# Second attention: the order of transposes, scores, batch maximum and last x2 rows in its first tiles

**Profiler page.** One profiled execution on the slowest core, in us unless ns is written; L12 is line 12 of the kernel. 1 busy time (PEld: TensorE's weight loads), 2 busy tenths in 40 slices (PEclk: granted clock), 3 DMA queues, 4 the chain that ended last, 5 costly groups with the idle time before them and its releaser, 6 DMA issues.

```text
span 185.2 us, 2969 instructions
## 1 busy us (share of the span) xinstructions
PE 151.8 (82%) x899; PEld 120.3 (65%) x899; DVE 133.9 (72%) x475; ACT 88.7 (48%) x229; POOL 84.7 (46%) x109
## 2 busy tenths in 40 slices
PE   0578699746357788989999888989999999999980
PEld 0325477622055556767888766789988797898870
DVE  3766876577978998728668999868487877664354
ACT  4324566365723224653663522325566866785220
POOL 2171672604924311101344241068848888867811
PEclk9999999996859999999999999999999999999997
DMA  4999990000330000000012210012343662134844
GB/s 107 304 262 339 375 350 10 2 0 0 113 113 0 7 0 0 0 0 26 6 57 58 60 28 0 0 25 50 41 107 58 159 142 33 14 32 36 140 115 113
DMA packets 17166, 15.19 MB, mean 82 GB/s; under 512 B 1948, under 2 KB 14768, under 8 KB 17024
## 3 DMA queue, kind: packets, MB, share of 16 engines
q1 hardware_dynamic: 14208, 13.31, 23.2%
q0 software_dynamic: 2944, 1.71, 7.9%
HBM read 12.03 MB, written 3.24 MB: 82 GB/s over the span
## 4 chain that ended last, share of the span: by engine, by line
PE 60%; DVE 26%; issue 6%; ACT 5%; DMA 1%; DVEq 0%; SPq 0%; ACTq 0%
PE bank L867 6%; PE bank L1221 6%; PE bank L1186 5%; PE bank L838 5%; PE bank L1192 4%; PE bank L1187 4%; PE bank L1137 4%; PE bank L891 3%; PE bank L1080 3%; PE bank L1198 3%; PE bank L844 3%; DVE h L1453 2%; PE bank L1213 2%; DVE nmax_a L1358 1%; PE bank L1118 1%
## 5 line engine op out<-in xcount | busy, mean ns | idle before, releaser
L570 POOL DMA_INDIRECT both_rows<-x,idx_s x14 | 22.4, 1601 | 4.7 <-issue 4.0
L1797 DVE TENSOR_TENSOR room<-bank,probsT 128x320 f32<-128x320 f32 x32 | 15.5, 490 | 12.2 <-ACT probsT L806 12.0
L1186 PE MATMUL bank<-xhl,whl 128*128 128x320 f32 x64 | 21.9, 351 | 1.0 <-ACT xhl L765 0.7
L806 ACT ACTIVATE probsT<-bank 128x320 f32<-128x320 f32 x32 | 13.9, 437 | 16.9 <-PE bank L1192 16.9
L1187 PE MATMUL bank<-xhl,whl 128*128 128x320 f32 x64 | 19.2, 308 | 0.0
L549 POOL DMA_INDIRECT keys<-z_rows,idx_g x11 | 11.2, 1022 | 12.5 <-DVE ws L1712 9.5
L844 PE MATMUL bank<-c 128*128 128x256 f32 x56 | 15.0, 415 | 0.0
L1192 PE MATMUL bank<-xhl,whl 128*128 128x320 f32 x64 | 14.4, 309 | 0.0
L1186 PEld LDWEIGHTS bank<-xhl,whl 128*128 128x128 f32 x64 | 12.0, 188 | 2.7 <-ACT xhl L765 1.0
L1187 PEld LDWEIGHTS bank<-xhl,whl 128*128 128x128 f32 x64 | 12.1, 189 | 0.4
L844 PEld LDWEIGHTS bank<-c 128*128 128x128 f32 x56 | 11.1, 208 | 1.5
(11 more groups left out here) (281 smaller groups left out, 391.5 us busy)
## 6 DMA issues: line engine op xcount, KB each, us to landing
w<-w_T SPq DMA_DIRECT2D x8, 512.0 KB, 3.9
w<-w_T SPq DMA_DIRECT2D x8, 256.0 KB, 8.6
keysT<-ctx_T SPq DMA_DIRECT2D x1, 1024.0 KB, 7.6
keys<-ctx_keys SPq DMA_DIRECT2D x1, 768.0 KB, 7.1
both_rows<-zero SPq DMA_DIRECT2D x8, 64.0 KB, 6.5
both_rows<-x_wt SPq DMA_DIRECT2D x4, 128.0 KB, 1.8
z_rows<-z_a SPq DMA_DIRECT2D x4, 128.0 KB, 2.0
tqc<-both_rows SPq DMA_DIRECT2D x1, 512.0 KB, 4.6
```

The costliest lines, as they stand in the source:

```text
L570: pool.indirect_dma_start(both_rows, bass.IndirectOffsetOnAxis(ap=idx, axis=0), rows, None, bounds_check=2 * TOK - 1, oob_is_err=False, co ...
L806: act.activation(silu[:, n % 2, :], bank[2 * (n % 2)][:, 0:CAP], ACT.Silu).then_inc(silu_e, 1)
L1186: pe.matmul(dst, whl[:, e % 2, 0, cols], xhl[:, e % 2, 0, :], start=True, stop=False)
L1797: dve.tensor_tensor(he[:, e % 2, c, :], bank[2 * (n % 2) + 1][:, 0:CAP], silu[:, n % 2, :], ALU.mult)\
```

**Old kernel.**

| what | value |
|---|---|
| median of 3 runs | 188.25 us |
| profiled execution | 187.05 us, span 185.2 us |
| TensorE matmuls busy | 151.8 us (82%) |
| VectorE busy | 133.9 us (72%) |
| ScalarE busy | 88.7 us (48%) |
| granted clock from 60.0 to 104.0 us | 1.00 |
| granted clock in the 10th to 12th of 40 slices (42 to 56 us) | 0.6, 0.8, 0.5 |
| own-part matmuls of one batch | 0.50 us for four |
| copy of an own-part column pair to `cb` | 0.21 us |

**Computes.**

```python
def _L1_xattn_ref(encoder_hc, decoder_hq, w_sim, b_sim, W_qv, b_qv):   # encoder_hc = layernorm(x2), decoder_hq = ctx
    w1, w2, w3 = (w_sim[:d], w_sim[d:2 * d], w_sim[2 * d:])
    Sim = (encoder_hc @ w1)[:, :, None] + (decoder_hq @ w2)[:, None, :] + jnp.einsum('bid,bjd->bij', encoder_hc * w3, decoder_hq) + b_sim[0]
    A = jax.nn.softmax(Sim, axis=2)
    hq_hat = jnp.einsum('bij,bjd->bid', A, decoder_hq)
    Batt = jax.nn.softmax(jnp.max(Sim, axis=2), axis=1)
    hc_bar = jnp.einsum('bi,bid->bd', Batt, encoder_hc)[:, None, :]
    hc_hat = jnp.broadcast_to(hc_bar, encoder_hc.shape)
    feats = jnp.concatenate([encoder_hc, hq_hat, encoder_hc * hq_hat, encoder_hc * hc_hat], axis=-1)
    return feats @ W_qv + b_qv
```

**Change tried.** In the first two steps of the loop the order on three engines is another. TensorE transposes the second tile's probabilities and makes the fourth tile's scores between the turn of the first batch's best scores and the spreading of its maximum, in the place of two filler matmuls (`keep_clock`). VectorE adds the batch maximum first, then takes the fourth tile's row maximum, and only then the last x2 rows. The last two tiles' rows are turned one step later (behind the fifth tile's scores), and the copy of the turned rows stands behind the fifth row maximum. The third batch's own part moves behind the values' matmuls. ScalarE follows: the second tile's copy ahead of the third exponential, the last batch's `guess_c` behind `take_lqT(2)`.

```diff
@@ ScalarE
             for i in range(NT + 5):
                 b, t = divmod(i, TPB)
-                if i < NT:
+                if i == 0 or 2 <= i < NT:
                     take_probsT("c", i)
+                if i == 0:
+                    take_probsT("c", 1)
                 if i + 2 < NT:
                     softmax_exp("c", i + 2)
-                if i == 0:
+                if i == 1:
+                    take_lqT(2)
                     guess_c(3)
-                if i in (1, 2):
-                    take_lqT(i + 1)
+                if i == 2:
+                    take_lqT(3)
@@ TensorE
-                if i < NT:
+                if i == 0 or 2 <= i < NT:
                     turn_probs("c", i)
-                if i + 2 < NT:
+                if i + 2 < NT and i != 1:
                     pe.wait_ge(lqT_ready, (i + 2) // TPB + 1)
                     scores("c", i + 2, lqT, keysT)
                 if i == 0:
                     turn_rows_c(2)
+                if i == 2:
+                    turn_rows_c(3)
...
-                if i in (1, 2):
-                    own_part(i + 1)
+                if i == 2:
+                    own_part(3)
                 if t == 0 and 1 <= b < NB + 1:
                     project(b - 1)
                 if i == 0:
-                    keep_clock(2, 4)
+                    turn_probs("c", 1)
+                    pe.wait_ge(lqT_ready, 2)
+                    scores("c", 3, lqT, keysT)
...
                 if i == 1:
-                    turn_rows_c(3)
+                    own_part(2)
@@ VectorE
-                if i == 2:
-                    take_zT("c", bank[5], 3)
...
-                if i + 2 < NT:
+                if i + 2 < NT and i != 1:
                     row_max("c", i + 2)
                 if i == 1:
                     normalise_c(3)
-                if i in (1, 2):
-                    take_own(i + 1, 1)
+                if i == 2:
+                    take_zT("c", bank[5], 3)
+                    take_own(3, 1)
...
-                if i == 0:
-                    take_x2(3)
                 if i < NT and t == 0:
                     dve.wait_ge(nMB_psum, b + 1)
                     dve.tensor_scalar(pm[:, i:i + TPB], mrow[:, i:i + TPB], SMALL[:, S_M + b:S_M + b + 1], None,
                                       ALU.add).then_inc(pm_ready, 1)
+                if i == 0:
+                    row_max("c", 3)
+                    take_x2(3)
...
+                if i == 1:
+                    take_own(2, 1)
```

**Estimate beforehand.** The prediction took TensorE to bound the kernel behind the change; the 1.1 us gained is spent in waiting on VectorE, so the sum is +0.15 us and the forecast 188.4 us, between 187.0 and 189.6.

**Outcome.** The edit cost 1.0% of the run time.

The changed kernel took 189.36 us (median of 20 runs, 187.84 to 191.21), the kernel before 187.16 us in 20 runs beside them (186.76 to 189.79). The ratio is 1.0104 with a 95% interval of 1.0082 to 1.0126: slower by about 1.95 us (0.0104 x 187.16). The ratio compares fast runs alone, without those over 1.5% above the fastest of their kernel; the medians of all runs lie 2.20 us apart.

The account below looks back on a forecast made before the run.

Parts of the forecast that it names:

- the sum behind it: Whole kernel: the 1.1 us gained is spent waiting on VectorE, leaving +0.15 us, below the spread of the runs.
- The gain forecast for the earlier batch maximum: Batch maximum's add on VectorE: ends near 73.35 us; weighted sums and values' matmuls start about 1.1 us earlier.
- The delay of the projection: First projection on TensorE, behind VectorE's last own-part column: starts near 80.45 us against 80.32.
- the last two rows be normalised in 0.60 us: VectorE's normalising ahead of the effective weights: last normalised rows end near 77.3 us instead of 76.33.
- The way from the copy of the turned rows to the projection: From 79.75 to 80.45 us: own-part matmuls 0.45, column copy 0.2 and handoffs.
- The steps between the rows and the copy: VectorE: normalised rows end near 77.3 us, effective weights near 78.5, copy of the turned rows near 79.75.
- The largest single part of the delay: VectorE: the fifth row maximum runs ahead of the turned rows' copy, which ends near 79.75 us, before 78.37.
- the strongest way to a slower end: TensorE idles three times between 73 and 80.5 us, clock falls, some 4 us of matmuls double: 192 us.
- the removal of the two filler matmuls: TensorE, 73 to 80.5 us: without these two clock-keeping matmuls it idles three times and the clock falls.

**Why the number held, and the sum behind it did not.**

**Main cause.** The change makes the kernel slower by 1.04% (0.82 to 1.26%), 189.36 against 187.16 us, since it moves the last x2 rows behind the batch maximum on VectorE and the copy of the turned rows behind a row maximum. In the profiled execution the first projection, which waits for the end of that chain, starts 12.28 us behind the first exponential of the second attention in place of 11.50. TensorE, after idling 1.89 of the 2.77 us ahead of it, then runs the projection and the spreading of the second batch maximum at a granted clock of 0.51: 3.41 us for 1.88. That is 0.78 + 1.53 = 2.31 us. With one filler matmul in each of TensorE's last two waits, and the projection just as late (12.32 us), the clock stayed at 1.00, the same work took 1.86 us, and the kernel took 187.74 us beside 187.96 of the kernel before in that session.

**The gain forecast for the earlier batch maximum was right.** Its add was to come 1.04 us earlier (74.14 to about 73.1 us) and came 1.0 us earlier. It bought nothing, as forecast: VectorE's later work, not the batch maximum, decides when the projection starts.

**The delay of the projection was mis-sized: +0.13 us forecast, +0.78 measured.** Two terms of the sum were too short. The prediction let the last two rows be normalised in 0.60 us, as before. In the changed kernel they take 1.03 us, because they now come late enough to meet GpSimd's product of the turned rows (0.77 us from 78.20 us). With only that product held back they took 0.60 us again and the projection started 0.37 us later than before instead of 0.78. The way from the copy of the turned rows to the projection was put at 0.70 us (79.75 to 80.45 us) and took 1.16 us: four own-part matmuls took 0.62 us where 0.45 was put in (0.50 in the kernel before), and the handoffs 0.30 us, 0.24 of them between the last column copy and the projection, where about 0.05 was left for them. The steps between the rows and the copy had been put 0.28 us too long, which hid part of the miss. The Trainium skill, "SBUF — State Buffer", § Who interferes with whom, says that VectorE in its two-port modes and GpSimd take one pair of ports by an exclusive lock, and that whoever comes second blocks fully. The trace agrees only in part: the second row, begun 0.09 us behind the product, took 0.77 us in place of 0.34, but it ended 0.09 us behind the product, which is sooner than a row that waits for the whole of it would. With the fillers put back the row began 0.05 us ahead of the product, and took 0.88 us. No run shows in which mode the row runs.

**The largest single part of the delay was named.** The copy of the turned rows was said to end late because a row maximum stands ahead of it. With that order alone undone the projection started 0.18 us later than before in place of 0.78; with that order alone put into the kernel before, it started 1.12 us later and the kernel took 189.05 us beside 187.96 (1.0056 times as long). The parts overlap: undone one at a time, this order gives back 0.60 and the held product 0.41 us of the 0.78.

**The clock was given as the strongest way to a slower end, not as the likeliest case; that step failed.** That TensorE idles three times and the clock then falls, as it did earlier in the kernel before, is what the profiled execution shows, about where it was named: "between 73 and 80.5 us" in the prediction, 78.3 to 81.1 us as measured, on the scale of before. Its price was set too high, 4 us of matmuls for a time of 192 us; the low clock lasted 3.41 us and cost 1.53. And its reason was wrong in part: the removal of the two filler matmuls was blamed. With them put back, behind the first spread, TensorE was busy without a break up to 78.3 us, the clock fell all the same, and the kernel took 190.00 us. It is the waits just ahead of the projection that matter, and fillers in these waits that help.

**The median lies in the forecast range of 187.0 to 189.6 us, but by the wrong sum and with luck**: +0.15 us was added up, about +1.95 is measured. The sum started from 188.25 us, the median of three runs; in twenty runs the kernel before has 187.16. From there the same sum gives 187.3 us, 2.1 us below what was measured.

**What stays open** is in how many executions the clock falls. Each kernel has one trace. The clock fell in all four with the changed order, or most of it, and no fillers in the last waits. It stayed in the kernel before, in the changed kernel with fillers in the waits, and in the kernel before with the copy alone moved behind the row maximum, though TensorE there idled 1.51 of the last 2.2 us, longer than the 1.30 of the last 2.18 us in which it fell with that order alone undone. The kernel with the copy moved alone has its two fillers in their old place; no run has them there in the changed order, so whether they helped is not shown. The timed runs lie in groups that fit the two pieces: fourteen of twenty of the kernel before from 186.76 to 187.30 us, three of the changed kernel from 187.84 to 188.02 (the delay alone), twelve from 189.09 to 189.64 (the delay and the fall) and five from 190.42 up. But timed runs carry no trace, and the scatter at 13 to 18 us, worth about as much as the fall (1.29 us in one trace), splits them too, so the fit is an argument. The measured 1.95 us, less 0.78 and divided by 1.53, would be a fall in about three of four executions, an estimate that takes the kernel before as free of falls. So idle time makes the fall likely here, and does not settle it. The Trainium skill, "TensorE: Matmul & The Clock Gate", § What's actually happening, describes two levels set by how busy the engine has been, watched on a beat that does not start with the kernel; the traces agree on the two levels (1.00 and 0.50) and on the scatter, and no run here shows the beat itself.

**What to carry to other kernels.**

When work is moved later on an engine with a fixed order, follow it to the last wait that it ends, and check at the new times what runs beside it on the other engines: here 0.41 of the 0.78 us of delay came from a GpSimd product that in the kernel before ran while VectorE had little to do (0.37 us of work from 78 to 79 us). A wait of TensorE can cost more than its length where the work behind it is dense matmuls: after 1.89 us of idle time 1.88 us of work took 3.41. Here filler matmuls helped in the waits just ahead of such work (187.74 us) and not some 4 us earlier (190.00 us). A row maximum that has time belongs behind the copy that releases TensorE: that order alone was worth 0.60 us of the projection's start.

**What the runs showed of the hardware that was not expected.**

The granted clock fell to half after waits of which none was over 0.70 us, with TensorE busy 0.88 of the last 2.77 us, and was back at 1.00 after 3.4 us of uninterrupted matmuls (82.39 to 85.80 us). The fall is not settled by the idle time alone: 1.51 of the last 2.2 us idle left the clock at 1.00 in one execution, 1.30 of the last 2.18 us idle did not in another. Two kernels that do the same up to 68 us can be 1.29 us apart there, as matmuls at 13 to 18 us took up to 2.04 us in place of 1.16 in three traces of seven. With fillers in the waits ten of eleven runs lay within 0.42 us, while the kernel before scattered by 2.4 us in the same session.
